# Gate and up projections from seven block products per chunk, and two buffers for the last transposed probabilities

### What does this kernel compute?

```python
x = x + tanh(g_xattn[0]) * xattn(layernorm(x), ctx_4096, ctx_4096, mask, wq, wk, wv, wo)
x = x + tanh(g_ffn[0]) * ffn(layernorm(x), W_gate, W_up, W_down)

def ffn(x, W_gate, W_up, W_down):
    up = jnp.einsum('td,fd->tf', xf, W_up)
    gate = jax.nn.silu(jnp.einsum('td,fd->tf', xf, W_gate))
    return jnp.einsum('tf,df->td', gate * up, W_down)
```

### Which lines change?

The feed-forward takes both halves of the rows at once. With the weights of a chunk (gate and up, each in two halves of the inner dimension) and the activations as 2 x 2 blocks, the four blocks of the result come from seven block products of sums (Strassen, in Winograd's form). The activation sums T1 to T4 are made once, after the last layer norm; the weight sums S1 to S4 once per chunk, on VectorE. VectorE adds the products from PSUM into the results. Two of the products (`p1`, `p2`) need no sums and run four chunks ahead. The hidden values of the second half are kept, and their down products run after the loop. Gate is loaded twice and up once per chunk, down twice.

In the last group P^T alternates between two pairs of tiles, and GpSimd in place of ScalarE normalises the probabilities of the last four slots.

```diff
+    def down_of(n):
+
+        if n in (FC - 1, FC):
+            return (1, 0) if n == FC - 1 else (0, FC - 1)
+        return n // FC, n % FC
+
+    last_weights = [("down", n, 0) for n in range(FC + 1, 2 * FC)]
...
+        ps_1 = [bank[n] for n in (0, 1, 5, 6)] + [bank[0]] * (FC - AHEAD_GATE)
+        ps_7, ps_64, ps_5 = bank[1], bank[3], bank[7]
+        ps_3 = [bank[2]] + [bank[7]] * (FC - 1)
+        ps_y = [[bank[5], bank[6], bank[2], bank[4]], [bank[0], bank[1], bank[3], bank[7]]]
...
+        def pt(u):
+
+            return (wq_hi[:, 0, :], wq_lo[:, 0, :]) if u >= UNITS - B and u % 2 else (pt_hi[:, :], pt_lo[:, :])
 
...
+            def block_product(ps, a_cols, b_of):
+
+                for k in range(2):
+                    c = slice(a_cols.start + k * P, a_cols.start + (k + 1) * P)
+                    mm = product(ps[:, :], (flat_hi[:, c], flat_lo[:, c]),
+                                 (b_of[0][:, k, :], b_of[1][:, k, :]), k == 0, k == 1)
+                return mm
...
+            b11 = xn_hi[:, 0, 0:2, :], xn_lo[:, 0, 0:2, :]
+            b21 = xn_hi[:, 0, 2:4, :], xn_lo[:, 0, 2:4, :]
+            t1 = xn_hi[:, 1, 0:2, :], xn_lo[:, 1, 0:2, :]
+            b22 = xn_hi[:, 1, 2:4, :], xn_lo[:, 1, 2:4, :]
+            t2 = t23_hi[:, 0, :, :], t23_lo[:, 0, :, :]
+            t3 = t23_hi[:, 1, :, :], t23_lo[:, 1, :, :]
+            t4 = t4_hi, t4_lo
+
+            def p1(f):
+                weights_ready(("first", f, 0))
+                if f == 0:
+                    pe.wait_ge(xh_lo_ok, HALF)
+                if f == AHEAD_GATE - 1:
+                    pe.wait_ge(acc_ok, UNITS)
+                if f >= AHEAD_GATE:
+                    pe.wait_ge(c11_ok, f)
+                at = first_at(f)
+                block_product(ps_1[f], slice(at, at + HB), b11).then_inc(p1_done, 1)
+
+            def p2(f):
+                pe.wait_ge(p1_ok, f + 1)
+                at = first_at(f) + HB
+                block_product(ps_1[f], slice(at, at + HB), b21).then_inc(p2_done, 1)
+
+            def p6(f):
+                weights_ready(("gate", f, 0))
+                if f == 0:
+                    pe.wait_ge(t23_lo_ok, HALF)
+                else:
+                    pe.wait_ge(c21_ok, f)
+                block_product(ps_64, sum_at(f, 2), t2).then_inc(p6_done, 1)
+
+            def p5(f):
+                if f == 0:
+                    pe.wait_ge(t14_lo_ok, 2 * HALF - 1)
+                else:
+                    pe.wait_ge(*((u4_ok, 1) if f == 1 else (c12_ok, f)))
+                    pe.wait_ge(c22_ok, f)
+                block_product(ps_5, sum_at(f, 1), t1).then_inc(p5_done, 1)
+
+            def p7(f):
+                if f == 0:
+                    pe.wait_ge(c11_ok, AHEAD_GATE)
+                else:
+                    pe.wait_ge(u3_ok, f)
+                block_product(ps_7, sum_at(f, 3), t3).then_inc(p7_done, 1)
+
+            def p4(f):
+                weights_ready(("up", f, 0))
+                pe.wait_ge(u2_ok, f + 1)
+                if f == 0:
+                    pe.wait_ge(t14_lo_ok, 2 * HALF)
+                block_product(ps_64, sum_at(f, 0), t4).then_inc(p4_done, 1)
+
+            def p3(f):
+                weights_ready(("gate", f, 0))
+                if f == 0:
+                    pe.wait_ge(b22_lo_ok, HALF)
+                else:
+                    pe.wait_ge(c22_ok, f + 1)
+                block_product(ps_3[f], sum_at(f, 4), b22).then_inc(p3_done, 1)
...
                 if g == G - 1 and b == 7:
-                    gate(0)
+                    last_transpose_x(4)
             project_out(UNITS - 1)
-            up(0)
-            gate(1)
-            last_transpose_x(4)
-            up(1)
+            p1(0)
             last_transpose_x(5)
-            down(0)
-            for t in range(1, STEPS):
-                if t + 1 < STEPS:
-                    gate(t + 1)
-                    up(t + 1)
-                if t <= 2:
-                    last_transpose_x(t + 5)
-                down(t)
+            p1(1)
+            last_transpose_x(6)
+            p2(0)
+            p1(2)
+            last_transpose_x(7)
+            p2(1)
+            p1(3)
+            p2(2)
+            p2(3)
+            p3(0)
+            p6(0)
+            p5(0)
+            p7(0)
+            p1(AHEAD_GATE)
+            p4(0)
+            p2(AHEAD_GATE)
+            for f in range(1, FC):
+                p6(f)
+                p5(f)
+                if f + AHEAD_GATE < FC:
+                    p1(f + AHEAD_GATE)
+                p7(f)
+                if f + AHEAD_GATE < FC:
+                    p2(f + AHEAD_GATE)
+                down(f - 1)
+                p4(f)
+                p3(f)
+            for n in range(FC - 1, 2 * FC):
+                down(n)
...
+            def t_high(n):
+
+                c, ts = slice(n * P, (n + 1) * P), t_sums[n % 2]
+                act.wait_ge(t_ok, 4 * n + 1)
+                act.activation(part(xn_hi, HALF + n)[:, 0:2, :], ts[:, DM + HB:].rearrange("p (k r) -> p k r", k=2),
+                               ACT.Copy).then_inc(t_hi_ok, 1)
+                act.wait_ge(t_ok, 4 * n + 3)
+                act.activation(t23_hi[:, :, :, c], ts[:, 0:DM].rearrange("p (t k r) -> p t k r", t=2, k=2),
+                               ACT.Copy).then_inc(t_hi_ok, 1)
+                act.wait_ge(t_ok, 4 * n + 4)
+                act.activation(t4_hi[:, :, c], ts[:, DM:DM + HB].rearrange("p (k r) -> p k r", k=2),
+                               ACT.Copy).then_inc(t_hi_ok, 1)
...
             def take_probs(u):
                 act.wait_ge(p_in[u % P_SLOTS], 16 * 4 * (u // P_SLOTS + 1))
                 if u >= 1:
-                    act.wait_ge(o_done, u)
-                act.activation(pt_hi[:, :], pt_raw[:, u % 2, :], ACT.Copy).then_inc(pt_hi_ok, 1)
+                    act.wait_ge(o_done, u - 1 if u > UNITS - B else u)
...
-                if u + AHEAD - 1 < UNITS:
+                if u + AHEAD - 1 < UNITS - HALF:
...
+            def t_parts(n):
+
+                ps, ts = ps_x_last[HALF + n], t_sums[n % 2]
+                dve.wait_ge(x_raw_ok, HALF + n + 1)
+                if n >= 2:
+                    dve.wait_ge(t23_lo_ok, n - 1)
+                    dve.wait_ge(t14_lo_ok, 2 * (n - 1))
+                dve.tensor_tensor(ts[:, DM + HB:], ps[:, 0:HB], x_half[:, n, 0:HB], ALU.subtract).then_inc(t_ok, 1)
+                dve.tensor_tensor(ts[:, HB:DM], ps[:, HB:DM], x_late[:, n, :], ALU.subtract).then_inc(t_ok, 1)
+                dve.wait_ge(t_ok, 4 * n + 1)
+                dve.tensor_tensor(ts[:, 0:HB], ps[:, HB:DM], ts[:, DM + HB:], ALU.subtract).then_inc(t_ok, 1)
+                sub(part(xn_lo, HALF + n)[:, 2:4, :], ps[:, HB:DM].rearrange("p (k r) -> p k r", k=2),
+                    part(xn_hi, HALF + n)[:, 2:4, :]).then_inc(b22_lo_ok, 1)
+                dve.wait_ge(t_ok, 4 * n + 3)
+                dve.tensor_tensor(ts[:, DM:DM + HB], x_half[:, n, HB:DM], ts[:, 0:HB], ALU.subtract).then_inc(t_ok, 1)
+
+            def weight_sums(f, which):
...
+                u, g = raw[:, up % RING, :], raw[:, gate % RING, :]
+                s1, s2, s3, s4 = (s_sums[:, n * HB:(n + 1) * HB] for n in range(4))
+                if 1 in which:
+                    dve.tensor_tensor(s1, u[:, 0:HB], u[:, HB:DM], ALU.add).then_inc(s_ok, 1)
+                    dve.tensor_tensor(s3, g[:, 0:HB], u[:, 0:HB], ALU.subtract).then_inc(s_ok, 1)
+                if 2 in which:
+                    dve.wait_ge(s_ok, 4 * f + 1)
+                    dve.tensor_tensor(s2, s1, g[:, 0:HB], ALU.subtract).then_inc(s_ok, 1)
+                    dve.wait_ge(s_ok, 4 * f + 3)
+                    dve.tensor_tensor(s4, g[:, HB:DM], s2, ALU.subtract).then_inc(s_ok, 1)
...
+            def early_gate(f):
+                dve.wait_ge(p2_done, f + 1)
+                if f >= PAST:
+                    dve.wait_ge(hid_early_ok, f - PAST + 1)
+                dve.tensor_tensor(silu_early[f % PAST], ps_1[f][:, :], p_first[f % PAST], ALU.add).then_inc(c11_ok, 1)
+
+            def second_u(f):
+                dve.wait_ge(p6_done, f + 1)
+                if f >= 1:
+                    dve.wait_ge(u3_ok, f)
+                dve.tensor_tensor(u2, ps_64[:, :], p_first[f % PAST], ALU.add).then_inc(u2_ok, 1)
+
+            def fourth_u(f):
+                dve.wait_ge(u2_ok, f + 1)
+                dve.wait_ge(p5_done, f + 1)
+                if f >= 1:
+                    dve.wait_ge(c12_ok, f)
+                dve.tensor_tensor(u4, ps_5[:, :], u2, ALU.add).then_inc(u4_ok, 1)
+
+            def third_u(f):
+                dve.wait_ge(p7_done, f + 1)
+                if f >= 1:
+                    dve.wait_ge(c21_ok, f)
+                dve.tensor_tensor(u3, ps_7[:, :], u2, ALU.add).then_inc(u3_ok, 1)
+
+            def late_up(f):
+                dve.wait_ge(u3_ok, f + 1)
+                if f >= 2:
+                    dve.wait_ge(hid_late_ok, f - 1)
```

(239 more changed lines are left out.)

220 lines of the change are left out of this document (140 added, 80 removed).

### Where does the old version spend its time?

One profiled execution on the slowest core, in us unless ns is written; L12 is line 12 of the kernel. 1 busy time (PEld: TensorE's weight loads), 2 busy tenths in 40 slices (PEclk: granted clock), 3 DMA queues, 4 the chain that ended last, 5 costly groups with the idle time before them and its releaser, 6 DMA issues.

```text
span 753.2 us, 11328 instructions
## 1 busy us (share of the span) xinstructions
PE 737.2 (98%) x3688; PEld 624.7 (83%) x3688; DVE 410.0 (54%) x691; ACT 479.3 (64%) x1322; POOL 387.1 (51%) x329
## 2 busy tenths in 40 slices
PE   7998999999999999999999999999999999999998
PEld 7877888888888888888888888888778888888886
DVE  5577666555575665655666555657773322232223
ACT  5788787667687776667777576767974432332331
POOL 3647466444465553544655354534673554455451
PEclk9999999999999999999999999999999999999999
DMA  9303433323333322333341333223551233343311
GB/s 321 131 27 112 141 98 113 99 84 99 97 117 118 103 86 84 116 95 113 106 132 57 99 98 99 70 84 105 176 181 43 84 98 109 87 151 106 95 43 56
DMA packets 71578, 79.72 MB, mean 106 GB/s; under 512 B 8032, under 2 KB 41440, under 8 KB 71520
## 3 DMA queue, kind: packets, MB, share of 16 engines
q1 hardware_dynamic: 71520, 79.00, 33.4%
HBM read 60.10 MB, written 18.87 MB: 105 GB/s over the span
## 4 chain that ended last, share of the span: by engine, by line
PE 86%; ACT 7%; DVE 3%; POOL 2%; issue 1%; DMA 1%; SPq 0%; ACTq 0%; POOLq 0%
PE bank L388 27%; PE bank L389 26%; PE bank L390 26%; PE bank L465 6%; ACT prob L677 1%; ACT prob L685 1%; POOL pt_lo L1022 1%; ACT swap L663 1%; ACT prob L641 1%; DVE stats L834 1%; DMA raw<-in_wv 1%; ACT swap L664 1%; POOL rstd L1036 1%; ACT wq_hi L631 1%; ACT pt_hi L692 0%
## 5 line engine op out<-in xcount | busy, mean ns | idle before, releaser
L1052 POOL TENSOR_TENSOR q_rot<-rope_c,rope_s 128x512 f32<-128x512 f32 x64 | 82.8, 1293 | 176.4 <-DVE rope_s L865 176.4
L860 DVE TENSOR_TENSOR rope_c<-bank,tables 128x512 f32<-128x512 f32 x80 | 55.4, 692 | 157.3 <-ACT swap L664 157.3
L1022 POOL TENSOR_TENSOR c_lo<-raw,c_hi 128x512 fp32r<-128x512 f32 x66 | 91.9, 1415 | 81.3 <-ACT c_hi L631 81.3
L663 ACT ACTIVATE swap<-bank 64x512 f32<-64x512 f32 x80 | 47.7, 596 | 113.1 <-PE bank L390 112.8
L388 PE MATMUL bank<-xn_hi,wq_hi 128*128 128x512 f32 x256 | 102.5, 400 | 2.7 <-DVE rope_c L860 2.5
L388 PE MATMUL bank<-wo_hi,ot_hi 128*128 128x512 f32 x256 | 100.2, 392 | 0.1
L390 PE MATMUL bank<-wo_hi,ot_lo 128*128 128x512 f32 x256 | 100.1, 391 | 0.0
L389 PE MATMUL bank<-wo_lo,ot_hi 128*128 128x512 f32 x256 | 100.1, 391 | 0.0
L389 PE MATMUL bank<-xn_lo,wq_hi 128*128 128x512 f32 x256 | 100.0, 391 | 0.0
L390 PE MATMUL bank<-xn_hi,wq_lo 128*128 128x512 f32 x256 | 99.7, 390 | 0.0
L631 ACT ACTIVATE c_hi<-raw 128x512 fp32r<-128x512 f32 x66 | 39.1, 621 | 86.9 <-PE bank L390 86.9
(11 more groups left out here) (91 smaller groups left out, 1672.3 us busy)
## 6 DMA issues: line engine op xcount, KB each, us to landing
raw<-in_w_ffn SPq DMA_DIRECT2D x66, 256.0 KB, 2.7
p_scratch<-turned SPq DMA_DIRECT2D x64, 256.0 KB, 2.0
pt_raw<-p_scratch SPq DMA_DIRECT2D x256, 64.0 KB, 2.0
raw<-in_wq SPq DMA_DIRECT2D x32, 256.0 KB, 2.8
raw<-in_wo SPq DMA_DIRECT2D x32, 256.0 KB, 3.0
q_rot<-in_ctx_t SPq DMA_DIRECT2D x8, 256.0 KB, 5.7
raw<-in_wv SPq DMA_DIRECT2D x8, 256.0 KB, 2.7
raw<-in_wk SPq DMA_DIRECT2D x8, 256.0 KB, 2.7
```

The costliest lines, as they stand in the source:

```text
L663: act.activation(swap[0:P // 2, n % 2, :], ps[P // 2:P, :], ACT.Copy)
L860: dve.tensor_tensor(heads(rope_c[:, n % 2, :]), heads(ps_rope[n % 2][:, :]), over_heads(cos_k if unit[2] == 0 else cos_q), ALU.mult).then_ ...
L1022: return pool.tensor_tensor(out_lo, whole, f32(hi), ALU.subtract)
L1052: pool.tensor_tensor(rotated(unit), rope_c[:, n % 2, :], rope_s[:, n % 2, :], ALU.add).then_inc(rot_ok, 1)
```

### How fast was the old version?

| | |
|---|---|
| time, median of 3 runs | 753.09 us (752.77 to 754.07) |
| the profiled execution: its time / its span | 754.96 us / 753.2 us |
| busy share of the span: PE, PEld, DVE, ACT, POOL | 98%, 83%, 54%, 64%, 51% |
| chain that ended last, by engine | PE 86%, ACT 7%, DVE 3%, POOL 2% |
| weight loads of the feed-forward | 66, 256 KB each, 2.7 us to landing |

### What happened to the run time?

New time over old: 0.9843, so faster.

| | before | after |
|---|---|---|
| time, median | 753.58 us (752.77 to 754.21, 4 runs) | 741.76 us (740.91 to 742.40, 4 runs) |
| ratio after / before | | 0.9843, 95% interval 0.9826 to 0.9860 |
| the profiled execution: time / span | 754.96 / 753.2 us | 740.91 / 739.0 us |
| matmuls in the records, DVE busy | 3688, 410.0 us | 3622, 469.9 us |

The change takes 11.8 us off. The windows of the kernel after, for the stretches of the earlier trace rows: length, then busy time and instructions of PE, PEld, DVE, ACT, POOL, granted clock, DMA share, GB/s.

A forecast was written before the change was run, and what follows sets the result against it. TensorE was taken to bound the feed-forward; 753.1 us less 14.7 for matmuls and 1.5 for attention, plus 4.5 for loop stalls and bridge, gave 741.4. It predicted 741.5 us, between 737.5 and 747.5.

The forecast's parts named there:

- this mechanism: Feed-forward: TensorE is busy for the whole window and nothing else waits, so each matmul removed is time removed.
- 14.7 us for the matmuls: Feed-forward: eleven chunks save 66 matmuls at 0.222 us each, 14.7 us, all on the path.
- the attention part: Last attention slots: second P^T buffer and normalisation moved to GpSimd give back about 1 to 2 us of TensorE idle time.
- the bridge: Before the first activation-sum product: 2 us lost as the sums pass ScalarE, VectorE and GpSimd behind nine products.
- 2 to 3 us of stalls in the last four chunks: End of the feed-forward loop: TensorE's 9.3 us of matmuls per chunk stall on VectorE work, 2 to 3 us lost.
- 9.0 to 12.6 us per chunk: Feed-forward loop: VectorE's work per chunk, from seven PSUM adds, four full SBUF operations and four half-width sums.
- The slower outcome: Feed-forward: both bank 7 turnovers stall in full, ten chunks lose 18 us, 757 us total; chance of slower 0.06.
- a handover: Bank 7 turnover in the loop: an estimated 0.2 us on top of VectorE's 0.69 us add.
- busy 6 to 8 us: Feed-forward before the change: ScalarE's claimed busy time in a 20 us window.

### Why was the prediction right, and which terms were not?

The forecast was 741.5 us (737.5 to 747.5), and the kernel took 741.76 us, 0.9843 (0.9826 to 0.9860) of before. **The main cause is the 66 matmuls that the seven block products remove, at 0.227 us each, 15.0 us, in a stretch in which TensorE sets the pace.** The forecast had this mechanism. With one of the seven products made twice per chunk, the kernel took 755.96 us, and each chunk grew by just the 1.36 us of six matmuls, from 12.24 to 13.60 and from 9.52 to 10.88.

- **The forecast took 14.7 us for the matmuls** (222 ns, from counts in a window): right, 15.0 by the distance of their starts.
- **It gave the attention part 1.5 us**, the waits for the low part of P^T. (P^T are the transposed probabilities.) That was read from the kernel before, whose TensorE waited 2.7 us for them. With one pair of tiles for P^T and the normalisation on ScalarE put back, the changed kernel took 744.33 us, 2.0 us more (2.6 by the traces), and waited 5.6 us for P^T; so the part was sized about right, but its gain pays for what the rest of the change costs in those slots. In the trace of that run GpSimd splits a weight directly ahead of P^T's low part in each of the last four waits; the kernel before split it earlier, ahead of the layer norm's values. No run changed that order alone, so what makes P^T later stays open. Between the traces of before and after the slots gave 0.5 us net.
- **It gave the bridge, from the attention to the first product of activation sums, 2 us**: 1.8 measured, 1.2 at the last output projection, where a row of the layer norm and the drain of the projection's PSUM bank come late together, and 0.6 ahead of that first product. With the row's transposes moved behind that projection the kernel took 740.51 us, not clear of the noise, and the projection itself waited 0.89 us, so what that place costs by itself stays open.
- **The step that failed: 2 to 3 us of stalls in the last four chunks.** There were none to speak of: a chunk took 9.52 to 9.59 us, and 42 matmuls are 9.52. The forecast charged VectorE 9.0 to 12.6 us per chunk, with up to 1.29 us for an operation between SBUF tiles, the mean of the kernel before. VectorE was busy 30.53 us of 40 there, 7.3 us per chunk: the last chunks have six adds, not seven, and the operations of 512 columns between SBUF tiles took 0.68 to 0.79 us. The 1.29 us was a mean of nine differences of 1.36 us that began inside a GpSimd split and one of 0.69 us between two splits (lines below), so it was the price of running inside a split, not of running in the same stretch. In the new order seven of the eight such operations of the chunk at 671 us begin when GpSimd is idle.
- **Not foreseen**: 0.3 us at each of two steps behind the loop, where down products start as GpSimd ends the low part of their weights (703.76 us for 1.29, the product at 705.20); ScalarE makes the high part only after VectorE's last products.
- **The slower outcome, a stall at both turnovers of one PSUM bank in every chunk, did not come**, but it was near. With two more VectorE adds per chunk (1.38 us) the kernel took 746.97 us, three of the last four chunks grew by 1.2 us, and TensorE waited 0.68 us there for the add that empties this bank. The 0.2 us that the forecast estimated for a handover came from no row; 0.14 us lay between the end of that add and the matmul.
- **A reading that was off**: ScalarE, "busy 6 to 8 us" of 20, has 5.59 in both windows of the feed-forward. Nothing hangs on it.

So the sum held because two terms were off in opposite directions: no stalls in the loop (2 to 3 us better), and less net gain in the slots with 0.6 us behind the loop (1.6 us worse). That the time came within 0.3 us of the forecast is luck; that it fell by some 12 us is not.

The collision itself. First the kernel before, a difference inside GpSimd's splits and the one between them (one split ends at 667.67 us, the next starts at 668.22), then the changed kernel, at the bridge and late in the loop (timeline: start, duration, engine, line, operation):

```profile
601.10 4.24 POOL L1022 TENSOR_TENSOR c_lo<-raw,c_hi 128x512 fp32r<-128x512 f32 x3 [4.41 <-ACT c_hi L631]
601.58 1.36 DVE L818 TENSOR_TENSOR ot_lo<-prob,ot_hi 128x512 fp32r<-128x512 f32 x1 [2.10 <-ACT ot_hi L803]
...
667.66 0.69 DVE L818 TENSOR_TENSOR ot_lo<-prob,ot_hi 128x512 fp32r<-128x512 f32 x1 [0.70 <-ACT ot_hi L803]
```

```profile
578.68 0.74 POOL L1398 TENSOR_TENSOR xn_lo<-bound,xn_hi 128x256 fp32r<-128x256 f32 x1 [1.65 <-ACT xn_hi L837]
...
579.51 0.85 POOL L1398 TENSOR_TENSOR wo_lo<-bound,wo_hi 128x256 fp32r<-128x256 f32 x1
...
579.68 1.23 DVE L1067 TENSOR_TENSOR wq_lo<-bound,wq_hi 128x512 fp32r<-128x512 f32 x1
...
580.32 1.18 POOL L1398 TENSOR_TENSOR xn_lo<-swap,xn_hi 128x256 fp32r<-128x256 f32 x1
580.83 1.22 DVE L1067 TENSOR_TENSOR wq_lo<-swap,wq_hi 128x512 fp32r<-128x512 f32 x1
581.46 1.18 POOL L1398 TENSOR_TENSOR wo_lo<-swap,wo_hi 128x256 fp32r<-128x256 f32 x1
...
670.89 0.69 DVE L1318 TENSOR_TENSOR q_rot<-bank,tables 128x512 f32<-128x512 f32 x1
670.90 2.40 POOL L1398 TENSOR_TENSOR c_lo<-k_rot,c_hi 128x1024 fp32r<-128x1024 f32 x1 [4.11 <-ACT c_hi L791]
```

At the bridge the two engines take turns: from 579.68 us on each difference starts before the other engine's has ended, and 0.69 us becomes 1.23, 0.74 becomes 1.18. The last of VectorE's two is what the first product of activation sums waited for. Late in the loop an add from PSUM beside a split keeps its 0.69 us. The Trainium skill says so too (SBUF — State Buffer, section "SBUF: two separate sides"): VectorE instructions with two SBUF inputs and GpSimd instructions that read SBUF hold one shared port pair in turn, for a whole instruction. The trace agrees as far as the durations show it: the later of the two is drawn out, in either direction.

### What carries over to other kernels?

Where a stretch runs TensorE without gaps, count the matmuls that a change removes and multiply by the distance of two starts; then look for the places where the new helper work stands in line (the seam into the stretch, its last steps) before charging every iteration. Cost an operation by its durations with and without the neighbour that slows it, and place the two apart in time; a mean over collisions says little about another order. When two changes come together, undo one in the presence of the other: the changes to P^T are worth 2 us beside the new feed-forward, though the slots came out only 0.5 us shorter in all. What they would be worth without it was not run.

### What I had not expected

A loop in which VectorE is busy 76% of the time (30.53 of 40 us), with PSUM banks used twice per chunk, held the matmuls to their 0.2267 us from chunk to chunk, ten times within 0.07 us. And the same wait of 1.84 and 1.85 us early in the program was followed by a lower granted clock in one execution (0.61 and 0.54 from 76 to 80 us) and by 1.00 in the other; the slot at 498 us started 1.58 us apart, as much as some of the terms that were being told apart here.
